# Turning the experts' gathered rows with transposing DMAs on half words

### What is the reference?

```python
x = x + xattn(layernorm(x), ctx, ctx)
h = layernorm(x)                                       # [128, 128, 256]
topk_w, topk_idx = top_k(softmax(h @ gate_w.T).T, 16)  # for each batch and expert
x_tok = take_along_axis(h, topk_idx)                   # the gathered rows, [128, 16, 16, 256]
g = einsum('becd,efd->becf', x_tok, Wg)
u = einsum('becd,efd->becf', x_tok, Wu)
eo = einsum('becf,edf->becd', gelu(g) * u, Wd) * topk_w[..., None]
out = x + scatter_add(eo, topk_idx) + shared_expert(h)
```

### Which lines change?

The normed rows are written to DRAM as half words: GpSimd copies each row of `x2` so that all low halves of its 256 words come first and all high halves second (`split_words`), and the store takes that copy. The gather brings the same bytes as before. SyncE then issues one transposing DMA for each step, from the gathered rows read as 2,048 half words on each partition into `words`, 16 blocks of 128 x 128 half words. VectorE puts low and high halves together into `slots` with two strided copies (`join_words`), and ScalarE and VectorE split `slots` where they split PSUM before. TensorE's eight transposes of each step are gone. SyncE's order becomes: the turn of the next step, then, in the steps with q over 0, a weight load.

```diff
             def store_rows(b, s):
-                sp.wait_ge(x2_done, b + 1)
-                sp.dma_start(xn_d[b], x2[s % 2][:, :]).then_inc(x2_st[s % 2], 16)
+                sp.wait_ge(x2w_done, b + 1)
+                sp.dma_start(xn_d[b], x2w[s % 2][:, :]).then_inc(x2_st[s % 2], 16)
...
+            def split_words(b, s):
+                pool.wait_ge(x2_done, b + 1)
+                wait(pool, x2_st[s % 2], 16 * (rounds(b, s, 2) - 1))
+                pool.tensor_copy(x2w[s % 2][:, :].rearrange("p (h d) -> p h d", h=2),
+                                 x2[s % 2][:, :].bitcast(u16).rearrange("p (d h) -> p h d", h=2)
+                                 ).then_inc(x2w_done, 1)
...
+        def turn_words(n, q):
+
+            m = n - SH
+            sp.wait_ge(xg_ld[q % 2], 16 * R * rounds(m, q % 2))
+            wait(sp, joined, m)
+            sp.dma_start_transpose(words[:, :, :], inp[q % 2][:, :, :].rearrange("p r d -> p (r d)").bitcast(u16)
+                                   ).then_inc(turned, 16)
...
-            store(SH - 1, 1)
-            for e in range(1, E):
-                for k in range(3):
-                    load_weight(e, k)
+            for m in range(E * Q):
+                e, q = m // Q, m % Q
+                if m < E * Q - 1:
+                    turn_words(SH + m + 1, (q + 1) % Q)
+                if m == 0:
+                    store(SH - 1, 1)
+                    for k in range(3):
+                        load_weight(1, k)
+                if q > 0 and e < E - 2:
+                    load_weight(e + 2, q - 1)
...
-            wait(pool, xt_done, used)
+            wait(pool, turned, used)
...
-        def slots_T(n, q):
-            m = n - SH
-            pe.wait_ge(xg_ld[q % 2], 16 * R * rounds(m, q % 2))
-            wait(pe, xlo_done, n)
-            for r in range(R):
-                for c in range(DC):
-                    last = pe.transpose(x_ps[:, c, r * P:(r + 1) * P], inp[q % 2][:, r, c * P:(c + 1) * P],
-                                        ident[:, :])
-            last.then_inc(xt_done, 1)
...
         def slots_hi(n, q):
-            act.wait_ge(xt_done, n - SH + 1)
+            act.wait_ge(joined, n - SH + 1)
             wait(act, gu_done, FC * (n - 1))
-            act.activation(xhi[q % 2][:, :, :], x_ps[:, :, :], ACT.Copy).then_inc(xhi_done, 1)
+            act.activation(xhi[q % 2][:, :, :], slots[:, :, :], ACT.Copy).then_inc(xhi_done, 1)
...
+        def join_words(n):
+
+            dve.wait_ge(turned, 16 * (n - SH + 1))
+            dve.wait_ge(xhi_done, n)
+            halves = words[:, :, :].rearrange("p (r h c) b -> p h c r b", h=2, c=DC)
+            for h in range(2):
+                last = dve.tensor_copy(
+                    slots[:, :, :].bitcast(u16).rearrange("p c (r b h) -> p h c r b", r=R, h=2)[:, h, :, :, :],
+                    halves[:, h, :, :, :])
+            last.then_inc(joined, 1)
...
             hidden_lo(n, s, 1)
+            if below(e, E - 1) or q < Q - 1:
+                join_words(n + 1)
             if final:
                 late_row(n - 1, 1)
```

More of the change, by code:

```diff
@@ L28 @@
 u32 = mybir.dt.uint32
+u16 = mybir.dt.uint16
 ALU = mybir.AluOpType
@@ L117, in attention_phase @@
         x2 = sh.x2
+        x2w = [sb(f"x2w{s}", [P, 2 * D], u16) for s in range(2)]
         x2T, lg = sh.x2T, sh.lg
@@ L189, in attention_phase @@
         x2_done = sem("x2_done")
+        x2w_done = sem("x2w_done")
         x2t_done = sem("x2t_done")
@@ L359, in body @@
                         residual(b - 1, s - 1)
+                    if live(b - 2):
+                        split_words(b - 2, s - 2)
                     if live(b + 6) and b > -6:
@@ L743, in second_norm @@
                 wait(dve, x2t_done, b - 1)
-                wait(dve, x2_st[s % 2], 16 * (rounds(b, s, 2) - 1))
+                wait(dve, x2w_done, b - 1)
                 dve.tensor_scalar(x2[s % 2][:, :], x1[s % 2][:, :], mv2[s % 2][:, 0:1], rs2[s % 2][:, 0:1],
@@ L938, in ffn_phase @@
     wts = sb("wts", [P, E, CAP])
+    words = sb("words", [P, Q * 2 * DC, P], u16)
+    slots = sb("slots", [P, DC, N])
     idx_e = [sb(f"idx{s}", [P, CAP], u32) for s in range(2)]
@@ L958, in ffn_phase @@
     we_done = sem("f_we_done")
-    xt_done = sem("f_xt_done")
+    turned = sem("f_turned")
+    joined = sem("f_joined")
     xhi_done, xlo_done = sh.xhi_done, sh.xlo_done
@@ L1031, in shared_body @@
                 load_tokens(n + 2, s)
+            if isinstance(n, int) and n == SH - 1:
+                turn_words(SH, 0)
             if at_least(n, 1):
@@ L1063, in gather @@
         def gather(n, e, es, q):
-            ready, used = count(pool, e + 1), count(pool, n - SH - 1)
+            ready, used = count(pool, e + 1), count(pool, 16 * (n - SH - 1))
             pool.wait_ge(gidx_done, 1)
@@ L1067, in gather @@
                 pool.wait_ge(idx_done, ready)
-            wait(pool, xt_done, used)
+            wait(pool, turned, used)
             for r in range(R):
                 pool.indirect_dma_start(
-                    out=inp[q % 2][:, r, :], out_offset=None, in_=xn_rows,
+                    out=inp[q % 2][:, r, :].bitcast(u16), out_offset=None, in_=xn_rows,
                     in_offset=bass.IndirectOffsetOnAxis(ap=idx_e[es][:, q * R + r:q * R + r + 1], axis=0),
@@ L1189, in shared_body @@
             down(n - 1, 1 - s, 1, None, True)
-            if not below(n, SH - 1):
-                slots_T(n + 1, 0)
             up(n, s, 1, 2, None)
@@ L1203, in expert_body @@
                 down(n - 1, 1, 1 - es, None, isinstance(e, int) and e == 0)
-            if below(e, E - 1) or q < Q - 1:
-                slots_T(n + 1, (q + 1) % Q)
             up(n, q % 2, es, 2, None)
@@ L1413, in slots_lo @@
             wait(dve, gu_done, FC * (n - 1))
-            dve.tensor_tensor(xlo[q % 2][:, :, :], x_ps[:, :, :], xhi[q % 2][:, :, :].bitcast(fp32),
+            dve.tensor_tensor(xlo[q % 2][:, :, :], slots[:, :, :], xhi[q % 2][:, :, :].bitcast(fp32),
                               ALU.subtract).then_inc(xlo_done, 1)
@@ L1467, in shared_body @@
                 routing(n)
+            if not below(n, SH - 1):
+                join_words(n + 1)
             finish(n - 1, 1 - s)
@@ L1570, in program @@
     x1_d = nc.dram_tensor("x1_rows", [B, S, D], fp32).ap()
-    xn_d = nc.dram_tensor("normed_rows", [B, S, D], fp32).ap()
+    xn_d = nc.dram_tensor("normed_rows", [B, S, 2 * D], u16).ap()
     xT_d = nc.dram_tensor("normed_rows_transposed", [P, B, DC, S], fp32).ap()
```

### What does the profiler show before the change?

One profiled execution on the slowest core, in us unless ns is written; L12 is line 12 of the kernel. 1 busy time (PEld: TensorE's weight loads), 2 busy tenths in 40 slices (PEclk: granted clock), 3 DMA queues, 4 the chain that ended last, 5 costly groups with the idle time before them and its releaser, 6 DMA issues.

```text
span 2644.7 us, 64630 instructions
## 1 busy us (share of the span) xinstructions
PE 2614.6 (99%) x22036; PEld 2320.6 (88%) x22036; DVE 1771.3 (67%) x6667; ACT 1508.2 (57%) x3339; POOL 1436.2 (54%) x1561
## 2 busy tenths in 40 slices
PE   8999999999999999999999999999999999999998
PEld 7888888888888888888888888888888888888887
DVE  8999999999999976764444455545554555455553
ACT  7899999999999984333333333333333333333332
POOL 6777777777777740000000156666666666666664
PEclk9999999999999999999999999999999999999999
DMA  4333333333333324222222244444444444444443
GB/s 127 96 92 91 93 93 95 90 95 92 96 92 97 102 72 155 96 96 96 95 94 92 72 108 85 74 85 85 88 75 82 84 88 76 82 85 83 86 62 41
DMA packets 197403, 237.20 MB, mean 90 GB/s; under 512 B 20977, under 2 KB 167793, under 8 KB 196977
## 3 DMA queue, kind: packets, MB, share of 16 engines
q1 hardware_dynamic: 146848, 165.35, 20.2%
q0 software_dynamic: 49152, 67.14, 16.0%
q10 hardware_dynamic: 1104, 0.79, 0.1%
HBM read 130.44 MB, written 102.76 MB: 88 GB/s over the span
## 4 chain that ended last, share of the span: by engine, by line
PE 95%; DVE 3%; issue 1%; POOL 0%; DMA 0%; ACT 0%; SPq 0%; DVEq 0%; ACTq 0%
PE bank L1146 40%; PE high L1167 21%; PE high L459 8%; PE bank L435 5%; PE low L481 4%; PE low L399 4%; PE high L470 3%; PE low L413 3%; PE low L1131 2%; PE high L493 2%; DVE sc L781 1%; PE low L390 1%; PE low L424 1%; PE high L507 1%; POOL out L1090 0%
## 5 line engine op out<-in xcount | busy, mean ns | idle before, releaser
L1146 PE MATMUL bank<-xhi,whi 128*128 128x512 f32 x1536 | 605.2, 394 | 0.0
L1146 PE MATMUL bank<-xhi,wlo 128*128 128x512 f32 x1536 | 598.3, 390 | 0.0
L1146 PE MATMUL bank<-xlo,whi 128*128 128x512 f32 x1536 | 597.9, 389 | 0.0
L1090 POOL DMA_INDIRECT out<-yo,idx x256 | 422.5, 1650 | 296.5 <-DVE yo L1445 205.9
L1070 POOL DMA_INDIRECT inp<-normed_rows,idx x256 | 279.8, 1093 | 427.9 <-DVE xlo L1406 315.0
L1256 ACT ACTIVATE nbias<-bank 128x512 f32<-128x512 f32 x384 | 228.9, 596 | 439.1 <-PE bank L1146 439.1
L781 DVE CUSTOM_DVE_ANT_0 sc<-bank,nbias 128x128 f32<-128x128 f32 x2048 | 452.0, 286 | 13.5 <-PE bank L435 12.6
L1262 ACT ACTIVATE hhi<-nbias 128x512 fp32r<-128x512 f32 x384 | 242.9, 632 | 363.5 <-DVE nbias L1420 363.4
L1427 DVE TENSOR_TENSOR hlo<-nbias,hhi 128x512 fp32r<-128x512 f32 x384 | 265.9, 692 | 270.8 <-ACT hhi L1262 270.8
L1167 PE MATMUL high<-whi,hlo 128*128 128x256 f32 x1520 | 430.1, 283 | 0.0
L1167 PE MATMUL high<-wlo,hhi 128*128 128x256 f32 x1520 | 430.1, 283 | 0.0
(11 more groups left out here) (123 smaller groups left out, 4573.3 us busy)
## 6 DMA issues: line engine op xcount, KB each, us to landing
xt<-in_x SPq DMA_DIRECT2D x128, 128.0 KB, 2.2
ct<-in_ctx SPq DMA_DIRECT2D x64, 256.0 KB, 3.1
x_rows<-x SPq DMA_DIRECT2D x128, 128.0 KB, 2.7
normed_rows<-x SPq DMA_DIRECT2D x128, 128.0 KB, 1.7
normed_rows_transposed<-x2T SPq DMA_DIRECT2D x128, 128.0 KB, 1.8
inp<-normed_rows_transposed SPq DMA_DIRECT2D x32, 512.0 KB, 5.3
res<-x_rows SPq DMA_DIRECT2D x32, 512.0 KB, 4.9
out<-yo SPq DMA_DIRECT2D x32, 512.0 KB, 3.3
```

The costliest lines, as they stand in the source:

```text
L1090: pool.indirect_dma_start(out=out_rows, in_=yo[q % 2][:, r, :], in_offset=None, out_offset=bass.IndirectOffsetOnAxis(ap=idx_e[es][:, q * R ...
L1146: last = pe.matmul(bank[:, :], w[k][ws][:, c * F + f * P:c * F + (f + 1) * P], x[s][:, c, :], start=m == 0, stop=m == len(parts) - 1)
```

### How long did it take before?

| what | value |
|---|---|
| time, median of 3 runs | 2647.34 us (2647.06 to 2647.58) |
| the profiled execution's own time | 2646.57 us |
| span of the profiled execution | 2644.7 us |
| TensorE busy | 2614.6 us, 99% |
| VectorE busy | 1771.3 us, 67% |
| ScalarE busy | 1508.2 us, 57% |
| GpSimd busy | 1436.2 us, 54% |
| chain that ended last | 95% TensorE, 3% VectorE |

### What happened to the run time?

The edit cost 2.1% of the run time.

The changed kernel takes 2703.49 us (median of 4 runs, 2699.76 to 2704.39) against 2647.23 us before: a ratio of 1.0209, 95% interval 1.0196 to 1.0222. It is 56 us slower, with 56 us of TensorE's work taken away.

The account below looks back on a forecast made before the run. TensorE limited the expert stage; late turns would make a loop of 17.5 to 25.8 us. 42 steps cost 0 to 347 us, 22 give back 19: 2628 to 2975; predicted 2800 us, 8 in 10 between 2600 and 3100.

Parts of the forecast that it names:

- the loop's length: Expert steps with a weight load: landing, join, further work, split, load and turn were to take 17.5 to 25.8 us.
- TensorE's eight turns: Expert stage, TensorE the limit: the turns are 0.88 us of each 17.54 us step; removing them saves at most 56 us.
- The turn is issued too late behind the load: SyncE, 42 steps: the turn stands behind a load awaiting the weight split, leaving 3.6 us to land before the join.
- the row scaling: Expert step, between the join and the tokens' subtraction: counted in the loop at 1.76 us.
- The loop without the landing: Expert steps with a load: join, scaling, subtractions, products, split and 0.4 us of issue, about 11.9 us together.
- The join: VectorE, expert step: two copies putting the turned half words together, 1.4 to 2.4 us by the nearest forms.
- The landing: The turning DMA: 3.9 us as for a load, plus 1.75 us at least or 10 us if priced by packets.
- 78 ns a packet: SyncE's queue: price per packet, giving 10 us for a turn of 2048 packets, each a row of 128 half words.
- The sum: Whole kernel: 42 steps cost 0 to 347 us more, the other 22 give back 19, so 2628 to 2975 us.
- The strongest way to a faster end: Expert stage: the turn lands within 3.6 us, the join fits VectorE's 3.26 us idling, 2591 us; faster had chance 0.24.

### Why was the prediction wrong?

The main cause of the measured outcome is SyncE's order. In 42 of the 64 expert steps the turning DMA stands behind a weight load, and that load waits for VectorE's weight split at the end of a step. The turn then lands about 9.1 us after its issue, VectorE waits for it, and the next split is late in its turn: a loop of 19.2 us on average in place of TensorE's step of 17.54. With the turn issued ahead of the load and nothing else changed, the kernel took 2602.19 us in place of 2703.49, 101 us less.

The prediction had this loop, and it had the direction. What failed is the loop's length: its middle was 21.65 us, 2.45 us too long, and 1.8 of these are in the part without the landing.

- *TensorE's eight turns are 0.88 us of each step, at most 56 us.* Right: without them the step is 16.66 us wherever TensorE is the limit.
- *The turn is issued too late behind the load and makes a loop through landing, join, scaling, subtraction, products and split.* Right in mechanism but for the row scaling: the chain of waits of the changed kernel runs through the others, in this order, and has ScalarE's high part of the tokens (1.07 us) where the prediction had the scaling. The prediction did not say which part of "behind the load" matters. With the wait for the split kept and the load put behind the turn the kernel took 2607.02 us; with the turn early, but a load of the same size ahead of it, 2613.69. Only both together cost 2703.
- *The loop without the landing is about 11.9 us.* This term failed. It took 10.1 in the step that the chain shows, from the landing at 1647.99 to the next turn's issue at 1658.10 us. The row scaling was put at 1.76 us by counting 0.88 twice, where the timeline's line gave 0.88 for both together, and it is not in the loop at all: it runs beside ScalarE's 1.07 us. The join was put at 1.4 to 2.4 us, and 11.9 is reached only with the 2.4; it took 1.39.
- *The landing is 5.65 to 13.9 us, the middle likeliest.* It was 9.1 behind a load, inside the bounds and 0.7 under the middle of 9.8. The prediction gave no reason for the middle, so that it came this near is luck. The upper bound stood on 78 ns a packet, a price read from packets of 1.5 KB; the turn's 252-byte packets took 21 ns, in a turn that had the queue to itself. At 21 ns the landing would have been 6.6 us (an estimate: 3.9 and 2,048 packets on 16 engines). The other 2.5 us were not priced: behind a load, the turn's issue on SyncE takes 3.6 to 5.1 us in place of 1.3 to 1.9, and the load itself lands in 4.8 us and not 3.9. How these make up the 2.5 was not tried.
- *The sum.* The loop was put at 17.5 to 25.8 us with 21.65 in the middle, and took 19.2. The 2.45 us too many are 103 us in 42 steps, about the 97 us by which 2800 was too high. With the loop as measured the same sum, 42 x (19.2 - 17.54) - 22 x 0.88 = 50 us, gives 2698 us; 2703.49 was measured, and 2699.76 in the profiled execution. The direction and the range were right; the size of the loss was put at nearly three times what it was, because the loop is only a little longer than the step that it replaces, and every error in its length counts against that small difference.
- *The strongest way to a faster end: the turn lands in time, 2591 us.* It did not happen in this kernel. With the turn issued ahead of the load it did, and gave 2602.19 us. Most of the 11 us that are missing are in gaps of TensorE, 8.4 us of them from 1600 to 2500 us, told below.
- *Nothing was said of the attention stage.* The copy into half words adds about 0.55 us of GpSimd's time to a batch and moved nothing.

### What carries over to other kernels?

When work moves from an engine to a DMA, its price can lie in the moment when the issue leaves its queue, as much as in the time to land: look at what stands ahead of it in program order, what that waits for, and whether it in turn waits for this DMA's result. Issue first what the next step needs, and behind it what has a step to spare: here that order alone is worth 101 us. In a sum, a loop that is to be compared with a step of nearly its own length must be built from rows read exactly, and a line that covers two operations counted once.

### What did the runs show of the hardware?

TensorE has short gaps for which the profile shows no wait. In the kernel with the turn issued first, they come once in each round of the program's loop over two experts (8 steps, 133 us). The chain of waits of that kernel:

```profile
1765.88 5.47 PE bank L1169 x24
1771.34 0.37 issue
1771.71 2.10 PE bank L1169 x8
1773.81 1.21 issue
1775.02 3.92 PE bank L1169 x16
```

The waits from 1600 to 2500 us (us in total, times, longest) have 8.4 us of them in this kernel, and 11.3 in the one with the turn early behind 512 KB loads into a spare tile:

```profile
PE bank L1169 <- issue: 8.4, 9, 1.8
...
PE bank L1180 <- issue: 11.3, 5, 2.6
```

The kernel before has none: there TensorE is busy for all of that stretch in the same loop. In these two kernels they came with more DMA traffic (a share of 0.63 and 0.67, where it was 0.46 before). But the changed kernel, at 0.63 too, has only 1.7 us of them beside its other waits, and what TensorE waits for was not tried.

Behind some of the gaps in which TensorE waited for VectorE, its clock was lower for a moment. This is a stretch of the changed kernel that begins behind a gap of 2.36 us, and the first matmul in it:

```profile
1746.00:1753.30 7.30, 7.28 (x26) 5.93 (x27) 3.31 (x6) 3.00 (x6) 5.72 (x4) 0.78 0.67 80
...
1746.02 0.79 PE L1169 MATMUL bank<-xhi,whi 128*128 128x512 f32 x1 [2.36 <-DVE nbias L1450]
```

The granted clock is 0.78 on average, that is partly the lower level of 1.2 GHz, and the 24 matmuls behind the gap take 7.22 us, where such a group takes 5.74 in most steps. In the chain of waits from 1530 to 2500 us four such groups took 7.12 to 8.65 us, together 7.3 us more than 5.74 each, and the others 5.72 to 5.75. So it is a small part of the loss; how much of it reaches the end was not measured.

The join's copies are cheap: 1024 half words on each partition, written with a step of two, take 0.75 us, hardly more than a dense copy of 1024 fp32 words (0.69, the high part of the weights).
